# Token rows scattered by region during the attention, and the shared expert split around the loop of experts

### What does this kernel compute?

```python
x = x + _L0_xattn_ref(_layernorm(x), ctx, ctx, mask, ...)   # 16 heads
x = x + _L0_ffn_ref(_layernorm(x), ...)                     # 8 experts, 2 per token
x = x + _L1_xattn_ref(_layernorm(x), ctx, ctx, mask, ...)
x = x + _L1_ffn_ref(_layernorm(x), ...)                     # 32 experts, 4 per token, and a shared one

# first mixture
topw, topi = jax.lax.top_k(softmax(xf @ gate_w), 2)         # combine: topw / sum, one-hot
h = gelu(_ln(einsum('td,edh->teh', xf, w1) + b1, ln1_g, ln1_b))
y = einsum('teh,ehd->ted', h, w2) + b2
out = _ln(einsum('td with combine', y) + xf, ln_g, ln_b)

# second mixture; cap = 320 slots per expert
w, idx = _gate(xf, wg)
xe = xp[buf_tok].reshape(E, cap, DIM)                       # rows gathered by expert
h = silu(einsum('ecd,edh->ech', xe, w1)) * einsum('ecd,edh->ech', xe, w3)
out = einsum('ech,ehd->ecd', h, w2) * buf_w.reshape(E, cap, 1)
y = zeros((N + 1, DIM)).at[buf_tok].add(out.reshape(E * cap, DIM))[:N]
z = silu(xf @ sw1) * (xf @ sw3) @ sw2                       # the shared expert
return y + z
```

### What does the change do?

In the first mixture every expert gets a region of 2048 rows in the table, so that a slot is expert x 2048 + place and the router's rows are scattered by batch during attention 0. The table's rows are zeroed two per partition and expert as each batch comes. `place_first` keeps a shorter chain on VectorE that gives every tile its expert, its first row and the number of rows in use; `w2` and the biases are loaded at the end of the attention. The slots of the second mixture are zeroed during `experts_first`.

In the second mixture the first four batches of the shared expert run before the loop of experts, and the other four after it. The low part of `w1` moves from GpSimd to VectorE. The experts' rows are added by index to planes of sums in memory: experts 0 to 15 use planes 0 and 1, experts 16 to 31 planes 2 and 3, in turn. The first two planes are loaded and added to the residual during the second half of the loop, tile by tile, the other two at the end, through six buffers. Empty slots point past the table and are dropped.

The core of the diff (pieces in the order of the file):

```diff
                         R.shift_x(pool, b - 1)
-                if exists(b, -2) and l == 1:
+                if exists(b, -2):
                     R.scatter(pool, b - 2, u)
             each_batch(pool, batch)
             batch(B, 0)
...
                 pool.wait_ge(R.xt_kept, B + 1)
             else:
-                pool.wait_ge(R.xn_kept, B + 2)
+                R.scatter(pool, B - 1, (B - 1) % 2)
...
-                    fill(sp, b)
+                    fill(sp, b, u, R)
...
                 sp.wait_ge(F.parts_cleared, B * 16)
             if fill:
-                sp.wait_ge(c["filled"], B * c["FILLS"] * 16)
+                load_tables(sp, p, c, shifted)
...
+        if part == 2 and self.l == 0:
+            ready()
+            then(nc.vector.scalar_tensor_tensor(self.slotf[:], self.idxf[:], float(N), self.pos[:], ALU.mult, ALU.add))
...
     def scatter(self, pool, r, u):
 
-        table = self.c["slots_in1"]
+        table = self.c[f"slots_in{self.l}"]
+        if self.l == 0:
+            pool.wait_ge(self.cleared[u], use_of(r, u) * 16 + 16)
         pool.wait_ge(self.slots_done, r + 1)
 
...
+def load_tables(sp, p, c, shifted):
+    PARTS = 4
+    sp.wait_ge(shifted, (B - 1) * H)
+    for n in range(PARTS):
+        at = slice(n * E0 // PARTS, (n + 1) * E0 // PARTS)
+        sp.dma_start(c["w2"][:, at].rearrange("p e k d -> p (e k) d"),
+                     p.dram["m0_w2"][at].rearrange("e (k p) d -> p (e k) d", p=P)).then_inc(c["tables_loaded"], 16)
+    sp.wait_ge(shifted, B * H)
+    for n, w in (("b1", H0), ("b2", D)):
+        sp.dma_start(c["m0_" + n][:].rearrange("p e w -> p (e w)"), across_partitions(p.dram["m0_" + n], E0 * w))\
+            .then_inc(c["tables_loaded"], 16)
+    sp.wait_ge(c["tables_loaded"], (PARTS + 2) * 16)
...
+            count = c["count"]
+            together(nc.vector.tensor_scalar(cnt_i[:], c["carry"][:], float(P - 1), None, ALU.add),
+                     nc.vector.tensor_scalar(region[:], count[:, 0:E], float(N), None, ALU.mult))
+            together(nc.vector.tensor_scalar(cnt_i[:], cnt_i[:], 7, None, ALU.arith_shift_right))
+            together(nc.vector.tensor_copy(ends[0][:], cnt_i[:]))
+            for n in range(3):
+                far = 1 << n
+                together(nc.vector.tensor_copy(ends[n + 1][:, 0:far], ends[n][:, 0:far]),
+                         nc.vector.tensor_tensor(ends[n + 1][:, far:], ends[n][:, far:], ends[n][:, :E - far], ALU.add))
+            together(nc.vector.tensor_tensor(starts[:], ends[3][:], ends[0][:], ALU.subtract),
+                     nc.vector.tensor_tensor(past[:], per_tile(count[:]), per_expert(ends[3][:]), ALU.is_ge))
+            together(nc.vector.tensor_reduce(TEF[:], past[:], AX.X, ALU.add),
+                     nc.vector.scalar_tensor_tensor(limit[:], starts[:], float(P), c["carry"][:], ALU.mult, ALU.add),
+                     nc.vector.scalar_tensor_tensor(offset[:], starts[:], float(-P), region[:], ALU.mult, ALU.add))
+            together(nc.vector.tensor_tensor(mine[:], per_tile(TEF[:]), per_expert(count[:, 0:E]), ALU.is_equal),
+                     nc.vector.tensor_scalar(TE[:], TEF[:], float(E - 1), None, ALU.min))
+            together(nc.vector.tensor_tensor(offsets[:], mine[:], per_expert(offset[:]), ALU.mult),
+                     nc.vector.tensor_tensor(limits[:], mine[:], per_expert(limit[:]), ALU.mult))
+            together(nc.vector.tensor_reduce(tile_offset[:], offsets[:], AX.X, ALU.add),
+                     nc.vector.tensor_reduce(tile_limit[:], limits[:], AX.X, ALU.add))
+            together(nc.vector.scalar_tensor_tensor(ROW[:], count[:], float(P), tile_offset[:], ALU.mult, ALU.add),
+                     nc.vector.tensor_tensor(UNUSED[:], c["tile_row"][:], tile_limit[:], ALU.is_ge))
+            together(nc.vector.tensor_scalar(UNUSED[:], UNUSED[:], float(EMPTY), -1.0, ALU.mult, ALU.add))
...
-            in_steps(sp, TILES0, [(0, load)], NB)
+                row = sp.value_load(ROW[0:1, bass.ds(j, 1)], min_val=0, max_val=E0 * N - P)
+                sp.dma_start(xg[u][:], c["slots_in0"][bass.ds(row, P), :]).then_inc(x_loaded[u], 16)
+            def clear(j, u):
+                sp.dma_start(cleared[bass.ds(j, 1)].rearrange("o p x -> p (o x)"), c["zero_row"][:]).then_inc(slots_cleared, 16)
+            in_steps(sp, TILES0, [(0, load), (0, clear)], NB)
+            sp.wait_ge(slots_cleared, 16 * TILES0)
             for u in range(NB):
                 sp.wait_ge(y_sent[u], 16 * (TILES0 // NB))
...
-                nc.vector.scalar_tensor_tensor(row[:, u:u + 1], xg[u][:, D:D + 1], float(EMPTY), later[:, u:u + 1], ALU.add, ALU.add)\
+                nc.vector.scalar_tensor_tensor(row[:, u:u + 1], xg[u][:, D:D + 1], UNUSED[:, bass.ds(j, 1)], later[:, u:u + 1], ALU.add, ALU.add)\
...
+            def load_early(t, u):
+                for v in range(NB):
+                    sp.wait_ge(row_sent[v], HALF1 // NB * ADDS)
+                sp.wait_ge(early_added, t + 1)
+                sp.dma_start(early[u], c["parts"][0:2 * N].rearrange("(k t p) d -> t p k d", k=2, p=P)[bass.ds(t, 1)]
+                             .rearrange("o p k d -> (o p) k d")).then_inc(early_loaded[u], 16)
+            in_steps(sp, E1, [(0, load_weights), (2, load_rows)], NB, late=[(LOAD_LAG, NT, load_early)], late_from=LATE)
             for u in range(NB):
...
 
-            def split(e, u):
-
-                pool.wait_ge(w_high, e * 2 + 1)
-                nc.gpsimd.tensor_tensor(upw[1][u % 2][:, 0], w[u][:, 0], upw[0][u % 2][:, 0].bitcast(fp32), ALU.subtract)\
-                    .then_inc(w1_low, 1)
...
             def add_rows(e, u):
 
-                pool.wait_ge(F.y_copied, e + 1 + 2)
+                pool.wait_ge(F.y_copied, e + FIRST + 1 + 2)
...
                 nc.gpsimd.tensor_tensor(hold[:, u:u + 1], one, one, ALU.mult).then_inc(y_freed, 1)
                 for s, (at, n) in enumerate(SLOT_TILES):
                     nc.gpsimd.indirect_dma_start(c["parts"], bass.IndirectOffsetOnAxis(ap=row[u][0:n, s:s + 1], axis=0),
-                                                 ys[u][0:n, s], None, bounds_check=ROWS1 - 1, oob_is_err=False)\
+                                                 ys[u][0:n, s], None, bounds_check=PLANES * N - 1, oob_is_err=False,
+                                                     compute_op=ALU.add)\
                         .then_inc(row_sent[u], 16)
...
-            in_steps(pool, E1, [(0, split), (3, add_rows)], NB, first=2)
+            in_steps(pool, E1, [(3, add_rows)], NB, first=2)
             for b in range(B):
-                pool.wait_ge(z_loaded[b], 16 * K1)
+                pool.wait_ge(z_loaded[b], 32)
                 z = Z[b % NZ]
-                for k in (0, 2):
-                    nc.gpsimd.tensor_tensor(z[:, k], z[:, k], z[:, k + 1], ALU.add).then_inc(z_paired, 1)
+                nc.gpsimd.tensor_tensor(z[:, 0], z[:, 0], z[:, 1], ALU.add).then_inc(z_paired, 1)
 
         @block.tensor
...
+            shared(0, FIRST)
             in_steps(pe, E1, [(0, turn), (1, up), (2, down)], NB)
-            pe.wait_ge(F.shared_low, 1)
-            in_steps(pe, B, [(0, lambda b, u: F.up(pe, E1 + b, u, lambda part: F.shared_parts[part][:, 0:2], S)),
-                             (2, lambda b, u: F.down(pe, E1 + b, u, lambda part: F.shared_parts[part][:, 2], [(0, P), (P, P)]))])
+            shared(E1 + FIRST, B - FIRST)
...
             def split(e, u):
                 dve.wait_ge(w_high, e * 2 + 1)
+                nc.vector.tensor_tensor(upw[1][u % 2][:, 0], w[u][:, 0], upw[0][u % 2][:, 0].bitcast(fp32), ALU.subtract)\
+                    .then_inc(w1_low, 1)
                 nc.vector.tensor_tensor(upw[1][u % 2][:, 1], w[u][:, 1], upw[0][u % 2][:, 1].bitcast(fp32), ALU.subtract)\
                     .then_inc(w23_low, 1)
...
+            def add_early(t, u):
+                dve.wait_ge(early_loaded[u], use_of(t, u, NB) * 16 + 16)
+                at = X[:, bass.ds(t, 1), :].rearrange("p o d -> p (o d)")
+                if not isinstance(t, int) or t > 0:
+                    dve.wait_ge(early_added, t + NB)
+                nc.vector.tensor_tensor(early[u][:, 0], early[u][:, 0], early[u][:, 1], ALU.add).then_inc(early_first, 1)
+                dve.wait_ge(early_first, t + 1)
+                nc.vector.tensor_tensor(at, at, early[u][:, 0], ALU.add).then_inc(early_added, 1)
+            def add_shared(item, b):
+                dve.wait_ge(F.down_made, item + 1 + F.NB)
...
+            def shared(first, batches, beside=None):
+                n = len(batches)
+                for s in range(B + 4 if beside else n + 3):
+                    if s < n:
+                        F.low_x(dve, first + s, s % 2, XNT[:, :, batches[s] * S:(batches[s] + 1) * S], S)
+                    if 3 <= s < n + 3:
+                        add_shared(first + s - 3, batches[s - 3])
+                    if 1 <= s <= n:
+                        F.gate(dve, first + s - 1, (s - 1) % 2, S)
```

(115 more changed lines are left out.)

190 lines of the change are left out of this document (80 added, 110 removed).

### What does the profiler show before the change?

How to read it: one execution, slowest core, us unless ns; L and a number is a source line. 1 busy time by engine, 2 the same in 40 slices (tenths; PEclk the granted TensorE clock), 3 DMA queues, 4 the chain that set the end, 5 groups by cost and what they waited for, 6 DMA issues and landing times. The chain is left out here.

```text
span 1248.5 us, 23265 instructions
## 1 busy us (share of the span) xinstructions
PE 950.3 (76%) x6065; PEld 754.0 (60%) x6066; DVE 733.0 (59%) x2293; ACT 498.5 (40%) x1040; POOL 437.5 (35%) x528
## 2 busy tenths in 40 slices
PE   2948799998402999994872998888507999999883
PEld 2836577776301566663661776676406888888783
DVE  3556366664501667774965668887524666666555
ACT  1312344445101344441340555445204666666531
POOL 1030012111173244343223103344441666666643
PEclk9967899999656999997995899999756999999998
DMA  6987777883081111113776976673126676666155
GB/s 197 302 197 172 163 162 171 177 207 115 23 312 67 44 57 61 61 58 96 257 252 102 168 167 143 148 159 139 45 81 191 201 218 191 204 215 192 63 180 168
DMA packets 132464, 191.20 MB, mean 153 GB/s; under 512 B 15212, under 2 KB 110136, under 8 KB 129328
## 3 DMA queue, kind: packets, MB, share of 16 engines
q1 hardware_dynamic: 120080, 160.29, 48.5%
q0 software_dynamic: 10624, 27.80, 6.2%
q10 hardware_dynamic: 1696, 2.36, 0.6%
HBM read 109.98 MB, written 81.46 MB: 153 GB/s over the span
## 5 line engine op out<-in xcount | busy, mean ns | idle before, releaser
L1044 ACT ACTIVATE probs<-ps_p 128x512 f32<-128x512 f32 x256 | 150.6, 598 | 185.0 <-PE ps_p L760 180.5
L896 DVE TENSOR_REDUCE neg_max<-ps_s 128x2 f32<-128x512 f32 x256 | 171.3, 686 | 85.6 <-PE ps_s L732 83.8
L732 PE MATMUL ps_s<-k_stack,q_stack 65*128 65x256 f32 (+1 forms) x512 | 136.6, 366 | 27.2 <-DMA q_stack<-qd 21.1
L760 PE MATMUL ps_p<-q_stack,k_stack 128*128 128x256 f32 x512 | 126.5, 332 | 0.0
L732 PEld LDWEIGHTS ps_s<-k_stack,q_stack 65*128 65x128 f32 (+1 forms) x512 | 98.3, 214 | 38.6 <-issue 21.3
L2187 POOL DMA_INDIRECT expert_parts<-ye,sum_row x96 | 105.5, 1099 | 25.1 <-issue 25.1
L760 PEld LDWEIGHTS ps_p<-q_stack,k_stack 128*128 128x128 f32 x512 | 99.7, 195 | 10.9
L1262 POOL TENSOR_TENSOR m_rstd<-m_var,minus_half 128x2 f32<-128x2 f32 x16 | 11.4, 713 | 269.0 <-DVE m_var L1256 269.0
L1718 ACT ACTIVATE ht<-ps_m0ht,m_ln 128x128 f32<-128x128 f32 x160 | 60.1, 456 | 83.8 <-PE ps_m0ht L1689 83.8
L1681 PE MATMUL ps_m0h<-m_w,xgt 128*128 x160 | 81.3, 632 | 2.4 <-issue 1.0
L1697 PE MATMUL ps_m0y<-m_w,ht 128*128 x320 | 75.9, 380 | 0.6 <-DVE ys L1756 0.4
(11 more groups left out here) (276 smaller groups left out, 2492.4 us busy)
## 6 DMA issues: line engine op xcount, KB each, us to landing
m_w<-in_m_w SPq DMA_DIRECT2D x96, 256.0 KB, 3.7
k_stack<-kd SPq DMA_DIRECT2D x96, 128.0 KB, 4.2
q_stack<-qd SPq DMA_DIRECT2D x96, 128.0 KB, 5.7
slots_in<-zero_row SPq DMA_DIRECT2D x8, 1360.0 KB, 9.0
xe<-slots_in SPq DMA_DIRECT2D x32, 272.0 KB, 2.7
kd<-k_parts SPq DMA_DIRECT2D x32, 256.0 KB, 2.6
vd<-v_ones SPq DMA_DIRECT2D x16, 512.0 KB, 3.8
qd<-q_parts SPq DMA_DIRECT2D x32, 256.0 KB, 2.7
```

Source lines behind the costliest of these rows:

```text
L732: last = nc.tensor.matmul(bank[:, qt], QS[u][0:rows, n, qt * P:(qt + 1) * P], KS[u][0:rows, n], start=not masked, stop=not masked or qt == ...
L760: last = nc.tensor.matmul(bank[:, kt], KS[u][:, h, kt * P:(kt + 1) * P], QS[u][:, h], start=in_rows and not masked, stop=not masked and in ...
L896: nc.vector.tensor_reduce(NMAX[u][:, :, n], ps_s[n % 2][:], AX.X, ALU.max, negate=True).then_inc(reduced, 1)
L1044: nc.scalar.activation(PT[:, h % NP], ps_p[h % 2][:], ACT.Exp).then_inc(probs_done, 1)
```

### What were the times without the change?

| what | value |
|---|---|
| median of 3 runs | 1240.12 us (1239.88 to 1245.35) |
| the profiled execution: its time, its span | 1250.2 us, 1248.5 us |
| PE, DVE, ACT, POOL busy | 950.3, 733.0, 498.5, 437.5 us |
| 345 to 375 us: PE busy, POOL busy, granted clock | 0, 22.77 us, 0.50 |
| 420 to 600 us (first mixture): PE busy, DMA share | 161.11 of 180 us, 0.21 |
| 900 to 940 us: PE busy, granted clock | 3.74 us, 0.50 |
| 940 to 1170 us (experts of the second mixture): PE, DVE, ACT, POOL busy, DMA share | 216.98, 141.02, 149.29, 140.07 of 230 us, 0.62 |
| 1170 to 1248.5 us (shared expert and sums): PE busy | 48.69 of 78.5 us |
| scatters of layer 0: issue to landing | 4.6 us, 32 of them |
| rows of the second experts to the planes: issue to landing | 3.5 us, 96 of them |

### What was expected?

Bounds: serial placement after the first attention, the second mixture's wait for rows and its tail, and the expert loop's chain of waits. 1240 - 26 - 38 + 20 + 4 + 3 = 1203 us, named as 1200, range 1170 to 1224.

### Did it help?

The edit cost 1.9% of the run time.

The kernel after took 1270.29 us (median of four runs, 1260.98 to 1280.36) against 1240.0 us (median of four). The ratio is 1.0186 with a 95% interval of 1.0135 to 1.0238: the kernel became slower. The slowest run, 1280.36 us, was in a slower state of the chip and is left out of the ratio, which is taken from the single runs and so is not the quotient of the two medians.

A forecast was written before the change was run, and what follows sets the result against it.

The forecast's parts named there:

- that is about 0.7 us more in the loop of each of 32 experts, near 20 us: Expert loop of the second mixture: GpSimd's split, moved to VectorE ahead of each expert's first products, adds near 20 us.
- The rival that was named: Expert loop: slow adding in memory makes experts wait, 3 us more each, 96 us; kernel about 1275 us; slower at all: 0.07.
- Placement: After the first attention: 28 of 32 serial scatters move into the attention, shortening TensorE's 55.1 us standstill; 26 us off.
- The side costs of this: Scatters inside the attention and clears inside the first mixture: about 3 us more.
- The tail: After the expert loop: four shared batches leave, two planes load instead of four; 78 us falls to about 40, 38 off.
- The early sums: On VectorE: the early sums should fit into its waits for ScalarE; no time was added for them.
- The head of the second mixture: Four shared batches fill the 27.7 us wait for gathered rows; draining between shared batches and experts costs some 4 us.
- the sum without the order: Whole kernel: the forecast's terms summed to 1203 us, with no term for the new order of load requests.

### Why was the prediction wrong?

The forecast was 1200 us, between 1170 and 1224 us, with a chance of 0.88 that the kernel would be faster. It took 1270.29 us, 1.0186 times the kernel before (1.0135 to 1.0238).

**Main cause: the rows of each expert are requested too late, and this closes a chain over two experts that the moved split lengthens.** In the loop of 32 experts SyncE, which requests the loads, got a new order: first three weight loads, then the gathered rows of an expert, one step later than before. The weight loads wait until the weights of an earlier expert have been split into high and low parts, and the rows stand behind them. So a chain runs from the last split on VectorE over three weight requests of about 0.4 us and the rows' load of 4.5 us to the transposes, the products, the gate and the next splits. The loop grew from 226.2 to 272.3 us, 17.6 instead of 14.6 us for two experts. Four kernels, two of them the kernel after with one edit undone and one with both, separate the two parts (loop in us):

| | low part of `w1` on GpSimd | on VectorE |
|---|---|---|
| rows requested first | 223.9 (226.2 in the kernel before) | 238.2 |
| rows two steps later, after the weights | 237.7 (238.6 in the kernel before) | 272.3 |

Each alone costs 12 to 14 us; together they cost 48.4 us (272.3 - 223.9), 20.3 us more than their sum (13.8 + 14.3). Each loop is that of one profiled execution. The lateness of the rows and the weights ahead of them in the queue were changed and undone together, so their shares are not known. Undoing either brought the whole kernel to about 1235 us (ratios 0.9923 and 0.9915 to the kernel before), undoing both to 1215.64 us (0.9795, 0.977 to 0.9821). The late rows put alone into the kernel before made that one 1.0141 times as long.

**The step that failed: "that is about 0.7 us more in the loop of each of 32 experts, near 20 us".** This was the forecast's only term for the loop, for the split that moved to VectorE; it put the new order of the requests at nothing. The loop grew by 46.1 us. The split's place in the chain was right: with the rows early, the loop took 238.2 us where it took 223.9 us with the split on GpSimd, 14 us against the 20 forecast. With the moved split in place, the order of the requests cost another 34.1 us (272.3 against 238.2 us). The prediction counted instructions on the engines that compute and did not follow the queue that feeds them, although the diff has the line.

**The rival that was named was not the cause.** It said that the adding in memory would take so long that each expert waits for the sums of two experts before, 3 us each, and that the kernel would take about 1275 us. That this is near the measured 1270 us is chance. The additions by index did grow dearer on GpSimd (1525 ns an issue; 972 ns with plain writes), but that chain did not bind. Plain writes took 16 us off the loop of the kernel after, and nothing once the rows were early (239.5 against 238.2 us). Part of the price can be the landing of the rows, 4.5 us with adding and 4.1 us without, on the chain once per two experts: an estimate of 0.4 us x 16 turns gives 6 us. TensorE was busy for 6.9 us less as well, at a clock of 0.95 and not 0.92. How the rest came about is not shown.

**The lower clock goes with most of what the two costs together took beyond their sum.** The same four loops, TensorE's busy and idle time in us and its granted clock:

| loop | busy | idle | clock |
|---|---|---|---|
| rows first, split on GpSimd | 211.1 | 12.8 | 0.98 |
| rows first, split on VectorE | 208.5 | 29.7 | 0.99 |
| rows late, split on GpSimd | 215.2 | 22.5 | 0.98 |
| rows late, split on VectorE (the kernel after) | 228.0 | 44.3 | 0.92 |

The idle times nearly add up: 16.9 and 9.7 us alone, 31.5 us together. The busy time does not: -2.6 and +4.1 us alone, +16.9 us together, for the same products. So about 15 of the 20.3 us are slower products and 5 us idle time. In 20-us stretches of the kernel after the clock was as little as 0.83; in the kernel before it was 1.00 from 970 us on. The pauses that TensorE made for rows were at most 2.8 us long, and not each was followed by a lower clock: the stretch from 1150 to 1170 us holds two, of 2.54 and 2.38 us, and shows 1.00. No run held the clock and changed the pauses, so what the chain would cost at full clock is not known.

**Placement: right, and larger than forecast.** The forecast took 26 us off the standstill after the first attention, because most scatters move into the attention; the first gathered tile came 35.2 us earlier (357.8 against 393.0 us), and TensorE's wait for it fell from 55.1 to 12.1 us.

**The side costs of this: 3 us forecast, 10.1 us measured, and 6.8 us more further on that had no term.** The forecast had 3 us for the scatters inside the attention and the zeroing of the other table inside the first mixture. The 40 tiles of the first mixture took 178.1 us instead of 168.0, with a DMA share of 0.34 instead of 0.18 and TensorE's wait for copied tiles 8.4 us instead of 0.7; the zeroing of the other table and the register load of each tile's first row are what is new on that queue. The stretch took 178 to 183 us in all six kernels with the new table. It was not tried by itself. Combination, projections and attention 1 together took 6.8 us more, and the profile shows one place for it: from 759.0 to 765.8 us, in attention 1, VectorE stands still for 6.84 us without a wait that the profile names, and TensorE waits 7.56 us for row maxima from it. The kernel after has this standstill, and so have the five made from it by undoing one or two edits (6.7 to 7.1 us); the kernel before has none, nor has it with the late rows. What causes it is open.

**The tail: 38 us off forecast, 21.3 us measured.** The forecast had it shrink to about 40 us, with four shared batches fewer and two planes of sums instead of four to load. From the last gathered transpose to the end it took 82.7 us before and takes 61.4 us now. The four moved batches left it, but it did not become as short as forecast. The last adds of the early sums stand in VectorE's order ahead of the remaining shared batches (chain of the kernel after, 1195 to 1262 us; `zeros` is a buffer that is used again for early sums):

```profile
1217.72 0.44 DVE x_res L2355
...
1218.24 4.07 DMA zeros<-expert_sums
...
1222.79 0.42 DVE x_res L2355
1223.22 0.65 DVE xet_low L2098
1223.91 1.65 PE ps_m1a L2054 x6
...
1247.41 3.10 DMA expert_sums<-expert_sums
1250.58 1.33 POOL expert_sums L2235
```

From 1216.28 us VectorE adds the last six of the 16 tiles of early sums, with a wait of 1.22 us for one of their loads, before it prepares the first of these batches at 1223.22 us. TensorE waits 4.9 us for it, starts at 1223.91 us at a lower clock (1.65 us for six products, 0.95 us in the later batches), and the last of the final sums starts at 1256.07 us. The early sums were forecast to fit into VectorE's waits; within the loop they do, at its end they do not. The code says why so many are left: their loads run from step 24 to step 39 of the queue's loop, and the weights of the last expert are requested in step 31. The cost was read from the trace and not tried by a run, and the 4.9 us are less than a third of the 16.7 us by which the tail missed its forecast; the rest is open.

**The head of the second mixture: 4 us forecast, 7.0 us measured.** The forecast put four batches of the shared expert into TensorE's wait for the first gathered rows and allowed 4 us for the change-over. They did fit: that wait was 27.7 us before, and none for the rows is longer than 2.5 us now. TensorE is busy there for 22.2 of 44.4 us, 2.6 of 37.4 us before, and still waits 11.4 us for VectorE ahead of the first batch.

**The forecast would have been too low even without the order.** With the rows requested first and the split left on VectorE, the kernel took 0.9923 of the time before, about 1230 us of 1240, where the sum without the order said 1203 and the range ended at 1224. With the split on GpSimd too it took 0.9795, about 1215 us, where the sum without its 20 us for the split says 1183. Between the two profiles the forecast missed by 50.5 us (13.5 us more, where 37 us less were forecast): the loop 26.1, the tail 16.7, the two side costs 13.9, the head 3.0, less 9.2 for the placement. The order of the requests made the kernel slower than before; it is not all that the sum had wrong.

### What carries over to other kernels?

When a loop's loads are reordered, write down for each load the last computation that its issue waits for, including that of the loads ahead of it in the same queue, and count the steps from there to its use. If that computation is only one or two steps away, it sets the pace together with the load's landing. Two costs on one chain can take more than their sum, here 48 us where each alone took 14: test each alone and both together, since undoing either alone would have been taken here for the whole cause.

### What did the runs show of the hardware?

- Rows requested right behind 768 KB of weights landed in 4.5 us (median; 2.7 to 5.6), and in 2.8 us (2.5 to 3.8) in the kernel before, where they went ahead of the weights of their step; 2.9 us with adding, the rows first again and the split on GpSimd. With the late order and the split on GpSimd it was 3.6 us, in the kernel before with late rows 3.8 us. The Trainium skill, "DMA: Bandwidth & Descriptors", section "Queues, rings and completion order", says that each DMA engine takes the descriptors of one queue in the order of its ring. The traces agree with that, 2.8 us ahead of the weights and 3.6 to 4.5 us behind them, but no run requested the rows from another queue.
- An addition by index cost GpSimd 1525 ns an issue (320 rows in three of them), a plain write by index 972 ns. With GpSimd making the split as well it was 1630 ns, and GpSimd was busy for 180.3 of 223.9 us in the fastest kernel.
- Waits for rows of 1.9 us on average (16.7 us in 9 from 950 to 1085 us, 2.8 at most) went with granted clocks of 0.83 to 1.00 in 20-us stretches of the loop, where 0.50 is 1.2 GHz and 1.00 is 2.4 GHz. With the rows early, where TensorE's waits from 960 to 1160 us were for splits and at most 0.9 us long, it was 1.00 in all but one of them from 950 to 1170 us.
